# A routed transformer block: router two groups deep, second layernorm's statistics taken inside attention

### What does this kernel compute?

```python
mod = (silu(c) @ wmod).reshape(4, 6, 1, 128)     # sa, ca, ga, sb, cb, gb; ga and gb kept at least 0.25 in size
h = layernorm(x) * (1 + ca) + sa
# 16 heads of 8; a band |i - j| <= half whose width (24 to 120) is worked out from the data
x = x + ga * (banded_softmax_attention(h) @ per_head_W_o @ Wfc + bfc)
h = layernorm(x) * (1 + cb) + sb
score = relu(h @ rw1 + rb1) @ rw2 + rb2          # router: 128 -> 512 -> 8 experts
gate = softmax over the two best experts of a token
ffn = sum over 8 experts of gate[:, e] * (relu(h @ W1[e] + b1[e]) @ W2[e] + b2[e])
return x + gb * ffn
```

### What does the change do?

- Statistics of the second layernorm (`bn_stats`, `bn_aggr`, of 28 or more of the 32 tiles) move from the router into VectorE's attention loop, behind the last step of each tile. ScalarE's square root goes; GpSimd makes 1/sqrt with a starting value and three Newton steps. GpSimd normalises groups 0 to 2 in attention and modulates 0 to 3; VectorE normalises groups 3 to 7; ScalarE did all of it before.
- The router's second product of a group is issued one group later and its sum two groups later. `PARTS` has four parts of 8 tiles (before: 4, 4, 8, 8, 8). The ranks' products stand at group last+3 (before last+2).
- W1 and W2 are loaded in three portions, two within attention, over buffers whose last reader is done; b1 and b2 are loaded at the start, b1 by rows and turned on TensorE.
- The loops of VectorE, ScalarE and GpSimd over attention's tiles are unrolled. `dispatch` has new thresholds.

```diff
+                def between(t):
...
+                    n = t - 4
+                    if 0 <= n < NT - 5:
+                        aggregated(e, n, n + 1)
+                    if 0 <= n + 1:
+                        moment(e, n + 1)
...
-                rounds(e, NT, SPANS, step, head=1)
+                for t in range(NT):
+                    step(t // 2, t % 2, t % SPANS)
+                    between(t)
...
-            PARTS = ((0, 4), (4, 8), (8, 16), (16, 24), (24, 32))
+        PARTS = ((0, 8), (8, 16), (16, 24), (24, 32))
...
+            def moment(e, n):
+                p_x.wait(e, (n + 1) // 2, (n + 1) % 2)
+                noted(e.bn_stats(stat2[:, n, :], x_all[:, n + 1, :]))
...
+            def group_of_router(e, g):
+                if g + 1 < NG:
+                    turned_rows(e, g + 1)
+                hidden(e, g, 0)
+                if g >= 2:
+                    summed(e, g - 2)
+                for p in range(len(PARTS)):
+                    if g == last_group(p) + 3:
+                        ranked(e, p)
+                hidden(e, g, 1)
+                if g >= 1:
+                    partial(e, g - 1)
+                hidden(e, g, 2)
+                hidden(e, g, 3)
...
+            def load_weights(e, up, down):
+                e.dma_start(w1_all[:, up, 0:FF], W1[up, :, :].rearrange("e d f -> d e f")).then_inc(d_wt, 16)
+                e.dma_start(w2_all[:, down.start * FF:down.stop * FF].rearrange("p (c d) -> p c d", d=D),
+                            W2[down, :, :].rearrange("e (c p) d -> p (e c) d", p=P)).then_inc(d_wt, 16)
...
                 def in_step(m):
 
                     if m < NT:
-                        e.wait_ge(t_a2, min(FC * NG, 8 + 4 * m // 5))
+                        e.wait_ge(t_a2, min(FC * NG, 4 * FC + 1 + 2 * m // 3))
...
+                for g in range(1, NG):
+                    if NH < g != 6:
+                        modulated(e, g)
...
+                        normal_rows(e, g + NH)
+                    if g == 4:
+                        place(e, 0)
+                    if g >= 2:
+                        token_scores(e, g - 2)
+                    for p in range(len(PARTS)):
+                        if g == last_group(p) + 2:
+                            choose_both(e, p)
...
+                e.wait_ge(d_rw, 64)
+                e.wait_ge(v_k, 3)
                 project(e, NI, 0)
+                a_e.wait(e, NI - 1, 1)
+                turned_rows(e, 0)
                 weighted(e, NI, 0, NT % 6, range(KBLK))
                 spread(e, NI, 0)
-                turned(0)
-                project(e, NI, 1)
```

More of the change, by code:

```diff
@@ L168, in build @@
         rstd2 = sb("rstd2", [P, NT])
-        nmr2 = sb("nmr2", [P, NT])
         NH = 3
         hn2 = [sb(f"hn2{u}", [P, 4, D]) for u in range(NH)]
+        PARTS = ((0, 8), (8, 16), (16, 24), (24, 32))
+        h_all = sb("h_all", [P, NT, XR])
+        gates = sb("gates", [P, 2, NT])
+        score = sb("score", [P, NT, NE])
+        m12 = sb("m12", [P, 2, NT])
+        rev = sb("rev", [P, NE])
+        upper = sb("upper", [P, P], BF16)
+        onesb = sb("onesb", [P, P], BF16)
+        basec = sb("basec", [P, 2, NE])
+        eqm = sb("eqm", [P, TPB, NE])
+        sc2 = sb("sc2", [P, TPB, NE])
+        rank = [sb(f"rank{k}", [P, 2, TPB]) for k in range(2)]
+        oh = [sb(f"oh{k}", [P, 2, TPB, NE]) for k in range(2)]
+        ohb = [sb(f"ohb{p}", [P, end - first, NE], BF16) for p, (first, end) in enumerate(PARTS)]
+        run = sb("run", [P, 2, NE])
+        posg = sb("posg", [P, TPB, NE])
+        posm = sb("posm", [P, 2, TPB, NE])
+        pos = sb("pos", [P, 2, NT])
+        pos_i = sb("pos_i", [P, 2, NT], I32)
+        newt = sb("newt", [P, NT])
+        io_j = sb("io_j", [P, NFH])
+        io_r = sb("io_r", [P, 2, NFH])
         g_scr = nc.dram_tensor("g_scr", (B, 4 * D), F32, kind="Internal").ap()
@@ L227, in build @@
         wv_sb = s1("wv_sb", [P, D])
-        hT = [s1(f"hT{u}", [P, GRP]) for u in range(2)]
-        vn = [s1(f"vn{u}", [P, 4, D]) for u in range(2)]
+        early = h_all[:, :, :].rearrange("p n d -> p (n d)")
+        hT = [early[:, u * GRP:(u + 1) * GRP] for u in range(2)]
+        vn = [early[:, (2 + u) * GRP:(3 + u) * GRP].rearrange("p (n d) -> p n d", n=4) for u in range(2)]
+        scp_w = s1("scp_w", [P, GRP])
         cvr = s1("cvr", [P, D])
@@ L916, in attend_sync, with sets @@
             def attend_sync(e):
[L918 to L921, removed]
+                def sets(first, end):
+                    with e.Fori(first, end) as i:
+                        for u in range(RING):
+                            e.wait_ge(p_vb.sem, i * RING + u)
+                            load_values(e, i * RING + u, u)
+                sets(1, 8)
+                t_s.wait(e, LOADED[0] // 2, LOADED[0] % 2)
+                load_weights(e, slice(0, 3), slice(0, 2))
+                sets(8, 10)
+                t_s.wait(e, LOADED[1] // 2, LOADED[1] % 2)
+                load_weights(e, slice(3, 5), slice(2, 4))
+                sets(10, SETS // RING)
             def attend_gpsimd(e):
@@ new lines, in normal, with turn @@
+                def normal(first, end):
+                    for n in range(first, end):
+                        e.tensor_scalar(hn2[n // 4 % NH][:, n % 4, :], x_all[:, n + 1, :], mv2[:, n, 0:1], rstd2[:, n:n + 1],
+                                        ALU.subtract, ALU.mult).then_inc(p_hn2, 1)
+                def turn(t):
+                    if t + 2 < NT:
+                        queries((t + 2) // 2, t % 2, t + 2)
+                    residual(e, t // 2, t % 2)
+                    if t + 2 <= NT:
+                        values((t + 2) // 2, t % 2, (t + 2) // 6, (t + 2) % 6)
@@ L938, in attend_gpsimd @@
                 drained(e, NG)
                 e.wait_ge(p_mod, nv["mods"])
[L940 to L953, removed]
+                for t in range(NT):
+                    turn(t)
+                    if t == 1:
+                        constants()
+                    if 0 <= t - EARLY < 3:
+                        refined(e, 0, 0, 4 * NH, t - EARLY)
+                    n = t - (EARLY + 3)
+                    if 0 <= n < 2 * NH:
+                        normal(2 * n, 2 * n + 2)
+                    if 2 * NH <= n < 4 * NH:
+                        token_modulated(e, n // 2 - NH, n % 2)
+                    if t == NT - 1:
+                        for k in range(3):
+                            refined(e, 1, 4 * NH, NT - 4, k)
@@ L974, in step @@
                             to_rows(e, i, u)
-                rounds(e, NT, SPANS, step)
+                for t in range(NT):
+                    step(t // 2, t % 2, t % SPANS)
             def attend_tensor(e):
@@ L1055, in step @@
                     normalise(e, i, u)
-                rounds(e, NT, SPANS, step, head=1)
+                def between(t):
+                    if t == 4:
+                        e.wait_ge(p_cst, N_CST)
+                    n = t - 4
[3 more added lines that the diff above has]
+                        moment(e, n + 1)
+                    if t == NT - 2:
+                        aggregated(e, NT - 5, NT - 4)
+                    if n == 4 * NH - 1 or t == NT - 2:
+                        kept(e)
+                        e.sem_inc(v_gs, 1)
+                    if t == NT - 1:
+                        moment(e, NT - 3)
+                for t in range(NT):
+                    step(t // 2, t % 2, t % SPANS)
+                    between(t)
         attn.close()
-        gates = sb("gates", [P, 2, NT])
         w1_all = sb("w1_all", [P, NE, FF + D + FC])
@@ L1232, in build, with noted, kept, per_tile @@
             v_y = Count(sem("m_v_y"), 1, RP)
+            def noted(ins):
+                k5[0] += 1
+                ins.then_inc(v5, 1)
+            def kept(e):
+                e.wait_ge(v5, k5[0])
+            def per_tile(t, n):
+                return strided(t, 0, [[1, n], [0, NE]])
+            def per_expert(t, n):
+                return strided(t, 0, [[0, n], [1, NE]])
+            def moment(e, n):
+                p_x.wait(e, (n + 1) // 2, (n + 1) % 2)
+                noted(e.bn_stats(stat2[:, n, :], x_all[:, n + 1, :]))
@@ new lines, in aggregated, with noted_here, kept_here, refined @@
+            def aggregated(e, first, end):
+                kept(e)
+                for n in range(first, end):
+                    noted(e.bn_aggr(mv2[:, n, :], stat2[:, n, :]))
+            nr = [0]
+            def noted_here(ins):
+                nr[0] += 1
+                ins.then_inc(p_nr, 1)
+            def kept_here(e):
+                e.wait_ge(p_nr, nr[0])
+            def refined(e, k, first, end, step):
+                mine = slice(first, end)
+                if step == 0:
+                    e.wait_ge(v_gs, k + 1)
+                    noted_here(e.tensor_scalar(var2[:, mine], mv2[:, mine, 1], EPS, None, ALU.add))
+                    kept_here(e)
```

(177 more changed lines are left out.)

417 lines of the change are left out of this document (137 added, 280 removed).

### What did one profiled run look like?

One profiled execution on the slowest core, in us unless ns is written; L12 is line 12 of the kernel. 1 busy time (PEld: TensorE's weight loads), 2 busy tenths in 40 slices (PEclk: granted clock), 3 DMA queues, 4 the chain that ended last, 5 costly groups with the idle time before them and its releaser, 6 DMA issues.

```text
span 510.5 us, 18267 instructions
## 1 busy us (share of the span) xinstructions
PE 462.1 (91%) x5492; PEld 370.0 (72%) x5493; DVE 388.2 (76%) x1037; ACT 382.3 (75%) x1587; POOL 299.6 (59%) x381
## 2 busy tenths in 40 slices
PE   7997999999999999999989899378999999999937
PEld 6565777777777676776764344268999999999937
DVE  6778899999999999999987868536556555578604
ACT  3677899999999999999988787135556557698720
POOL 6984555556665555566421477777777776545540
PEclk9999899999999999999987999769999999999977
DMA  8282111111111111111006862253343226323226
GB/s 228 65 227 84 30 38 44 44 43 44 43 36 34 40 42 44 44 42 38 8 2 190 196 130 69 74 124 82 104 109 99 83 88 218 89 68 109 78 79 200
DMA packets 67103, 43.50 MB, mean 85 GB/s; under 512 B 13422, under 2 KB 62326, under 8 KB 66906
## 3 DMA queue, kind: packets, MB, share of 16 engines
q1 hardware_dynamic: 61242, 33.02, 24.3%
q0 software_dynamic: 4544, 9.38, 5.3%
q10 hardware_dynamic: 1248, 0.20, 0.2%
HBM read 26.93 MB, written 15.64 MB: 83 GB/s over the span
## 4 chain that ended last, share of the span: by engine, by line
PE 53%; ACT 19%; DVE 13%; issue 8%; POOL 4%; DMA 2%; DVEq 1%; SPq 1%; ACTq 0%; POOLq 0%
ACT pr L969 17%; PE pAm L1756 14%; PE pSpm L1764 7%; PE pScm L1764 6%; PE pO L864 6%; PE pS L996 5%; PE pRF L875 4%; DVE nmax L1034 3%; PE pAm L1681 3%; DVE prT L889 3%; POOL xs L1316 2%; DMA x_all<-in_L_attn_x 1%; PE pS L1000 1%; POOL hn L327 1%; PE pXm L1748 1%
## 5 line engine op out<-in xcount | busy, mean ns | idle before, releaser
L969 ACT ACTIVATE pr<-pS,nmax 128x152 f32<-128x152 f32 x512 | 192.1, 395 | 12.8 <-DVE nmax L1034 12.5
L1429 ACT ACTIVATE act<-pAm,w1t 128x128 f32<-128x128 f32 x312 | 89.8, 377 | 58.2 <-PE pAm L1756 57.1
L969 ACT ACTIVATION_READ_ACCUMULATOR pr<-pS,nmax 128x1 f32 x512 | 109.2, 213 | 0.0
L1326 POOL DMA_INDIRECT y_scr<-ys,si x78 | 78.2, 1002 | 43.5 <-PE pAm L1756 27.4
L996 PE MATMUL pS<-kT,qbd 64*128 64x152 f32 x1024 | 101.4, 317 | 1.3 <-ACT pr L969 0.9
L1034 DVE TENSOR_REDUCE nmax<-pS 128x4 f32<-128x608 f32 x128 | 96.6, 755 | 5.4 <-PE pS L1000 5.1
L1042 DVE STREAM_TRANSPOSE prT<-pr 128x640 f32<-128x640 f32 x96 | 81.1, 845 | 8.7 <-ACT pr L969 2.5
L1756 PE MATMUL pAm<-hgT,w1t 128*128 128x128 f32 x624 | 84.7, 280 | 1.7 <-DVE w1t L1570 1.7
L996 PEld LDWEIGHTS pS<-kT,qbd 64*128 64x128 f32 x1024 | 72.3, 187 | 16.1 <-ACT pr L969 1.3
L1756 PEld LDWEIGHTS pAm<-hgT,w1t 128*128 128x128 f32 x624 | 78.1, 197 | 2.0 <-DVE w1t L1570 1.8
L841 POOL TENSOR_TENSOR x_all<-xg,xa 128x128 f32 (+1 forms) x33 | 15.1, 459 | 109.5 <-ACT xa L847 109.5
(11 more groups left out here) (267 smaller groups left out, 689.7 us busy)
## 6 DMA issues: line engine op xcount, KB each, us to landing
vrep<-v_scr SPq DMA_DIRECT2D x132, 64.0 KB, 1.9
hg<-xs SPq DMA_DIRECT2D x78, 65.0 KB
h_all<-y_scr SPq DMA_DIRECT2D x16, 256.0 KB, 4.8
v_scr<-vn SPq DMA_DIRECT2D x8, 256.0 KB, 2.9
w_all<-in_L_ffn_W SPq DMA_DIRECT2D x2, 1024.0 KB
out<-h_all SPq DMA_DIRECT2D x16, 128.0 KB
x_all<-in_L_attn_x SPq DMA_DIRECT2D x3, 512.0 KB, 6.1
y_scr<-ys,si POOLq DMA_INDIRECT x78
```

What stands on the lines that cost most here:

```text
L969: e.activation(pr[:, hg, q * WIN + EDGE:q * WIN + EDGE + SPAN], scored(j, gi)[:, lo:lo + SPAN], ACT.Exp, bias=nmax[:, k:k + 1], scale=-1.0 ...
L1326: e.indirect_dma_start(out=y_scr, out_offset=bass.IndirectOffsetOnAxis(ap=si[:, j:j + 1].bitcast(U32), axis=0), in_=ys[j % R // 2][:, j % ...
L1429: e.activation(ac(u)[:, k, :], pU[u % W][:, k, :], ACT.Relu, bias=w1t[u // 2 % 4][:, u % 2, FF + D + k:FF + D + k + 1]).then_inc(a_up.sem, 1)
```

### How long did it take before?

| what | us |
| --- | --- |
| median of 3 executions | 511.49 (509.01 to 511.9) |
| the profiled execution | 512.18 |
| its span in the profile | 510.5 |
| TensorE busy | 462.1 (91%) |
| VectorE busy | 388.2 (76%) |
| ScalarE busy | 382.3 (75%) |
| GpSimd busy | 299.6 (59%) |

### Faster or slower?

Slower: a run takes 1.6% more time than it did.

The changed kernel takes 520.25 us (median; 517.33 to 522.28) beside 511.87 us of the kernel before on the same chip: ratio 1.0161, 95% interval 1.0129 to 1.0193. It is slower by 8.4 us. The profiled execution has a span of 517.9 us, 7.4 us above the one before.

A forecast was written before the change was run, and what follows sets the result against it. Attention's circle of waits and GpSimd's 32 serial dispatches before the experts were taken to set the time. 511.5 + 7 (statistics) + 6 (dispatches) - 2 = 522.5 us; it said 521 us, 80% range 505 to 530.

The forecast's parts named there:

- first dispatch near 295 us, the experts 6 us later: Between attention and experts: the eight-tile first part starts GpSimd's 32 dispatches about 6 us later, and the experts with them.
- the router's start 2 to 3 us sooner: Router: the new order starts group 0, which began at 270.3 us, 2 to 3 us sooner and fills gaps.
- this idle time: Before the experts: TensorE stands idle while the late dispatches run; no length was given.
- the statistics cost attention 7 us: Attention: statistics cost 0.31 us a tile, 8.7 us over 28 tiles, counted as 7 because some waits overlap.
- that circle of waits: Attention, each tile: exponentials, last turn, normalise, first maxima, exponentials again; ScalarE waits about 0.35 us for VectorE's first maxima.
- the way to the other side: VectorE's slack absorbs statistics, router 6 us earlier, dispatches from 284, kernel about 505 us; faster by over 0.5%: chance 0.22.
- 2 us back for unrolled loops and for ScalarE's normalising: Loops unrolled and ScalarE's normalising gone: 2 us won back in the sum.

### Why was the prediction right in its time and wrong in half of its sum?

**The main cause of the loss is that the first part of the router's choices has eight tiles instead of four, so that the 32 indirect DMAs (`dispatch`) on which the experts' start hangs begin later.** The kernel took 520.25 us after the change and 511.87 us before. With only the first part cut in two again the changed kernel took 515.71 us (5.8 us less by the ratios, 3.9 us by the spans), and with only the first two parts made one the old kernel took 517.30 us beside 512.57 us. Each way the first of the DMAs moved: from 293.1 to 287.9 us, and from 288.5 to 293.9 us. So the parts make about half to 70% of the loss; the rest is spread over the terms named further down. The DMAs run one after the other, usually one each 1.27 us: from the first to the 32nd it is 40.9 us in the old kernel, where TensorE is busy with the router beside most of them, and 42.3 us in the new one, where TensorE stands idle from 315 us on.

**Forecast: first dispatch near 295 us, the experts 6 us later. Right for the delay behind attention.** The first dispatch came at 293.1 us, 4.5 us later than before, and the experts' first product with W1 5.3 us later (342.16 and 336.82 us). But the forecast's two numbers don't fit each other: with attention 7 us longer and 2 us won back, as its sum has it, a further delay of 6 us puts the first dispatch at 299.5 us and not at 295. Taken as the sum takes it, as what comes on top of attention, the 6 us are right: from attention's last step to the first dispatch the new kernel took 6.1 us more. The Trainium skill ("Perfetto Trace Analysis", section "DMA Instruction — SWDGE (GPSIMD)") says that such an instruction's record ends when its descriptors are made, not when the data has moved. The trace agrees: the 32nd has a record of about 1 us and its transfer took 2.4 us, to 337.8 us.

The forecast put the router's start 2 to 3 us sooner; the first hidden product stood at 265.2 us where it was 270.3 us, 5 us sooner, and TensorE had finished the router's products some 10 us sooner. None of that reached the end. TensorE then stood idle for 24.9 us, until the rows of the 32nd DMA were there. The forecast had seen this idle time coming, not its length. In the old kernel GpSimd still had 2.2 us of memory sets to do between the first rows being ready (286.3 us) and the first DMA. The change does them earlier, but puts two copies of the positions on GpSimd in their place: from 290.8 us, when VectorE's positions are there, to the first DMA it is 2.3 us.

**Forecast: the statistics cost attention 7 us, because ScalarE waits once a tile for VectorE's first maxima and they stand wholly in that circle of waits. Wrong, and this is the step that failed.** Attention didn't get longer: it ended 1.6 us sooner, of which about 1.5 us is a slow tile that came by chance in the old profiled execution. The wait was real, but it was read as if VectorE ran without a pause through the circle. VectorE's timeline of the old kernel shows the pauses, which differ from tile to tile: in one tile of two it waits 0.18 us for TensorE's scores just in front of the maxima; in the other it waits for ScalarE's exponentials, 0.17 us, and goes from its last step of a tile straight to the maxima. The old kernel, and then the new one:

```profile
156.02 0.84 DVE L1042 STREAM_TRANSPOSE prT<-pr 128x640 f32<-128x640 f32 x1 [0.17 <-ACT pr L969]
...
160.04 0.25 DVE L909 TENSOR_TENSOR oT<-pO,rbc 128x128 f32<-128x128 f32 x1
160.22 0.78 DVE L1034 TENSOR_REDUCE nmax<-pS 128x4 f32<-128x608 f32 x1
...
166.67 0.25 DVE L909 TENSOR_TENSOR oT<-pO,rbc 128x128 f32<-128x128 f32 x1
167.10 0.79 DVE L1034 TENSOR_REDUCE nmax<-pS 128x4 f32<-128x608 f32 x1 [0.18 <-PE pS L1000]
```

```profile
171.75 0.25 DVE L948 TENSOR_TENSOR oT<-pO,rbc 128x128 f32<-128x128 f32 x1
171.92 0.16 DVE L1344 BATCH_NORM_AGGREGATE mv<-stat 128x2 f32<-128x6 f32 x1
172.00 0.26 DVE L1339 BATCH_NORM_STATS2 stat<-x_all 128x6 f32<-128x128 f32 x1
172.18 0.77 DVE L1107 TENSOR_REDUCE nmax<-pS 128x4 f32<-128x608 f32 x1
```

From the last step to the maxima it is 0.43 us with the pair in between, just as long as in the old tile that waited for the scores. In the other old tile it was 0.18 us, and there the wait for ScalarE is what has gone. VectorE was busy for 132.3 of 140 us from 60 to 200 us, which leaves 0.38 us a tile, just above the 0.31 us that a pair takes; after, it is busy for 136.8 us. That VectorE's slack could take the pair was named in the prediction, as the way to the other side, and it is what happened, but only together with the unrolled loops. With a pair added to the old kernel and VectorE's loop alone unrolled, a tile took 6.95 us in place of 6.84 us and the kernel 515.80 us beside 512.57 us. With ScalarE's and GpSimd's loops unrolled as well, a tile took 6.80 us and the kernel 510.45 us beside 512.00 us. A second pair in the changed kernel then cost 0.27 us a tile (7.07 us where it was 6.80 us) and the kernel took 527.32 us: the slack is used up.

**Forecast: 2 us back for unrolled loops and for ScalarE's normalising. The size isn't borne out.** The old kernel's tiles took 6.80 and 6.88 us in turn, the new one's 6.80 us, some 1 us in all; one tile of 7.1 us and one of 7.3 us in the new kernel take most of that away again. An edit of the changed kernel whose attention is the same, and which had the slow early tile too, ended attention 0.6 us before the old kernel. Nothing shows a gain from ScalarE's normalising, 15 us of its time in the router. The old kernel's chain holds three pieces of it, 1.25 us together; the new one's holds 2.38 us of the normalising that VectorE now does, behind a wait of 3.8 us for GpSimd's 1/sqrt. From attention's last step to the first dispatch the changed kernel with the parts of the old one took 25.4 us, the old kernel 24.5 us.

**What the sum left out.** First, the hand-over of a part now has two copies on GpSimd between two dispatches. The second part's took 1.7 us from the end of one dispatch to the start of the next, where 0.3 us is usual; that is the 1.4 us by which the 32 dispatches take longer. Second, the expert tiles take 1.8 us longer. TensorE waits in both kernels for VectorE, which works out the second half's tiles of experts; then TensorE goes on at full clock before, and at half clock after. Stretches of the old kernel (window, length, busy us of TensorE, its weight load, VectorE, ScalarE and GpSimd, then the granted clock, DMA share and GB/s), and of the new one (window, length, TensorE's busy us, granted clock, DMA share and GB/s):

```profile
350.00:352.00 2.00, 1.65 (x15) 1.45 (x14) 1.81 (x7) 1.14 (x4) 1.70 (x2) 1.00 0.50 121
352.00:354.00 2.00, 0.70 (x6) 0.70 (x7) 0.83 (x2) 0.00 (x0) 1.39 (x3) 1.00 0.10 33
354.00:356.00 2.00, 2.00 (x21) 2.00 (x20) 1.85 (x6) 1.14 (x4) 1.69 (x2) 1.00 0.20 70
```

```profile
356.00:358.00 2.00, 0.91 (x9) 1.00 0.26 67
358.00:360.00 2.00, 1.03 (x7) 0.92 0.12 37
360.00:362.00 2.00, 2.00 (x11) 0.50 0.19 62
362.00:364.00 2.00, 2.00 (x15) 0.73 0.41 104
```

The idle time is 1.65 us in the old kernel and 2.06 us in the new one, and in the new one 11 and 15 products pass in slices of 2 us that hold 20 or 21 at full clock: 14 products less, which at 0.11 us each (8 in 0.89 us at full clock) are 1.5 us. With the 0.4 us of longer idle time that is about the 1.8 us. All eight traces of the case divide the same way at this gap. In the four of the changed kernel and its edits TensorE is idle for 2.06 to 2.08 us and the clock falls to half behind it; in the four of the old kernel and its edits it is idle for 1.56 to 1.73 us and the clock stays full. The longer gap and the fall go together in all of them; that one brings the other isn't shown, since no run changed the gap alone. The run meant to keep the clock up, with 26 unused products in TensorE's long idle time, failed in that (the clock fell to half before the experts all the same) and took 520.80 us. Why VectorE's work in front of the gap takes longer in the changed kernel stays open.

**So that the time came out at 520.25 us for a forecast of 521 us is in part luck.** The sum was +7 for attention, +6 for the dispatches and -2, 11 us in all, and the 521 us that it named lie 1.5 us below the sum, for no reason given. By the milestones it was -1.6 for attention, +6.1 from there to the first dispatch, +1.4 within the dispatches, -0.6 between the last of them and the experts' first product, and +1.8 within the experts: 7.1 us, where the spans differ by 7.4 us. The 5 us that the sum had for attention and for what comes back weren't there; the 3.2 us that it left out and the 1.5 us by which 521 lies below it made up for most of them. The direction was right for a reason that holds, the delayed dispatches.

### What carries over to other kernels?

Where a late stage starts on a serial series of slow instructions, look for what releases the first of them. Here TensorE finished the router 10 us sooner and nothing came of it, while a batch size that made the first release 5 us later cost nearly that. Before work is charged to a circle of waits, add up all the waits of the engine that gets it within one round, and see who ends them: if they are others, the work can be free up to that sum, as the pair of 0.31 us was beside 0.38 us, and what comes on top cost 0.27 of its 0.31 us. It was free only once the loops of the other engines were unrolled. The old kernel's parts, 4, 4, 8, 8 and 8 tiles, start early for the price of one more hand-over; other ways to cut the first part weren't run.

Before two profiled executions are compared by their milestones, see whether both have the same clock in the same places. Here one early tile that was 1.5 us longer by chance hid how little attention had changed.

### What did the runs show of the hardware that wasn't expected?

- TensorE's granted clock fell from full (2.4 GHz) to half (1.2 GHz) after an idle time of only 2.5 us that followed 22.6 us of unbroken full-size products; until 346 us it stayed there. In the expert tiles it fell behind 2.06 to 2.08 us of idle time within 4 us, in four traces of four, and not behind 1.56 to 1.73 us, in four of four. The Trainium skill ("TensorE: Matmul & The Clock Gate", section "What's actually happening") says that the gate goes by "how busy the PE has been recently", and its table has these two levels as its two states; slices that lie within one level show 1.00 or 0.50 here, which agrees.
- In early attention the clock fell to half for some us in four profiled executions of eight, whatever the kernel: over 50 to 60 us 0.66 to 0.83 of full speed was granted there and 1.00 in the other four, and one tile took 8.3 to 9.1 us in place of 6.8 us. What decides it isn't shown.
- Hardware loops on engines that seem to have time to spare can set the pace: with them in ScalarE (busy 132.9 of 140 us in attention) and GpSimd (80.0 of 140 us), and a pair of statistics added on VectorE, tiles of 6.88 and 7.02 us came in turn; unrolled, the same work took 6.80 us a tile. Which of the two loops it is wasn't separated.
